# Graph network on one core: 10 of 26 edge columns by one-hot products on TensorE instead of 7, with their weight rows in two lots

## Chip, cores and metric

The kernel runs on one core of a Trainium2 chip. The metric is the device time of one execution in microseconds. PE is TensorE, PEld its weight loads, DVE is VectorE, ACT is ScalarE, POOL is GpSimd and SP is SyncE, which issues plain DMAs.

## What is computed

A graph of 12,500 nodes with 16 features and 412,500 edges, sorted by destination, goes through two blocks. The first has three edge-conditioned convolutions, the second one pass with a maximum.

```python
def _nnconv(x, src, dst, edge_attr, ew, eb, rw, rb):
    W = (edge_attr @ ew + eb).reshape(edge_attr.shape[0], x.shape[1], rw.shape[1])
    xj = x[src]
    msg = jnp.einsum('ei,eio->eo', xj, W)
    agg = jax.ops.segment_sum(msg, dst, num_segments=x.shape[0])
    return agg + x @ rw + rb
...
# block 1: layernorm, relu, then three _nnconv with batchnorm and relu between, a linear layer, residual
# block 2: layernorm, relu, then
    msg = inputs[src] * timestamp
    h = jax.ops.segment_max(msg, dst, num_segments=inputs.shape[0])
    return h @ W.T + b
```

## The kernel before, in words

**Tiling.** Each of the 128 partitions owns a stream of 3,224 consecutive edges, worked in 124 chunks of T = 26 columns, so a chunk is 26 x 128 edges. Two slots (SLOTS) alternate: the gather buffer `gathered` (G), `idx`, `attr`, `pe_attr`, `run`, `keys`, `hot_key` and `xe` exist twice. `edges` (L562) runs one pass over all chunks; it is called for three convolution layers and once for the maximum.

**Two ways to fetch the source rows.** Of the 26 columns, the first `tg = T - tp` are gathered by POOL, one indirect DMA per column (L467). For a convolution a table row holds 144 numbers (16 output features times 8 edge attributes and a bias, precomputed per node); for the maximum it holds 16. The last `tp` columns (TP_CONV = 7, TP_MAX = 8) are made by PE: ACT turns the keys of the source nodes into one-hot rows in four zones (`hot_zones`, L508: four Abs into `apart`, four Relu into `hot_key`; `not_near`, L530), PE multiplies them with the node table held in two parts (`pe_step`, L635: eight matmuls and a closing one with `near_mask`, L645, into one of four PSUM banks `pG`), and DVE takes the one row that is meant by a maximum (`pick`, L740, into `xe`). Step j uses bank j % 4, so it waits on `s_pick` for an earlier step's pick.

**From features to weight rows.** In a convolution the picked features need the 144-wide rows too: PE transposes `xe` (`pe_turn`, L648), ACT copies the result to `xeT` (`act_turn`, L702), and PE multiplies it by a block diagonal `edge_w` (`pe_product`, L655) in pieces of three columns.

**DVE's order in a chunk c** (`body`, L749), with c1 and c2 the next chunks: the product of the gathered rows with the edge attributes (L803), its sum over attributes (`total`, L800), the indices for the gathers of c2 (`pool_columns_read`, L773), the product of PE's rows with the attributes (L813), their sum, picks 4 and up of c1 (`next_picks`), pick 0 of c2, eight scans along the stream (L828), pick 1 of c2, eight scans, picks 2 and 3 of c2. **PE's order** (`pe_body`, L671): steps 4 to 6 of c1, steps 0 and 1 of c2, the transposition for c1, steps 2 and 3 of c2, the product for c1. **ACT's order** (`act_body`, L722): the attributes of c1 into `pA` and `pe_attr` (`act_factors`), the copy to `xeT`, nine zone operations for the chunk after c2. **SP** (`sp_body`, L597) loads keys and near keys once a slot's one-hot rows are made, then attributes, and stores the scanned chunk.

The gathers of c2 go to the buffer that chunk c has just given back, so a run of gathers belongs to the chunk after the next one, and chunk c1 reads rows that an earlier run fetched. In the opening of a pass the indices of the first two chunks are handed over together, so the first run has twice as many gathers.

## Time and profile before

| | us |
|---|---|
| median of 3 runs | 17216.25 (17206.6 to 17221.77) |
| the profiled execution | 17210.01 |
| its span, first to last instruction | 17208.1 |
| PE busy / POOL busy / DVE busy / ACT busy | 9142.1 / 9400.6 / 6814.2 / 4870.1 |
| granted TensorE clock, share of full | 0.708 |

The profiled execution lies 6 us under the median. A row of the trace's timeline gives the start in us from the span's start, the duration, the engine with the line, the operation, what it writes from what, how many instructions are merged, and in brackets the engine's idle time before it with what ended it. "issue" means that the engine waited for nothing that the profile shows, "remote" that a semaphore rose with no instruction found that had just ended.

### The profile page before, as it was taken

Reading aid. Unit: us, or ns where it says so; the run is one execution under the profiler, and the core shown is the slowest. Engines: PE = TensorE matmul, PEld = TensorE weight load, DVE = VectorE, ACT = ScalarE, POOL = GpSimd, SP = SyncE. Lnnn points to the kernel's source line nnn. Section 1 sums busy time; section 2 is a strip of 40 time slices with the busy share of each in tenths; the row PEclk is TensorE's granted clock in tenths of the full one; section 3 lists DMA queues with packets and bytes.
Section 4 is the critical chain, followed back from the end, with each engine's and each line's share of the span. In section 5 each row is a group of like instructions: output and inputs, shape, how many; then the busy total and the mean of one; then the engine's idle time right before and its main releaser. Section 6 shows DMA issues by size and latency. Waiting matters only on the chain.

```text
span 17208.1 us, 141150 instructions
## 1 busy us (share of the span) xinstructions
PE 9142.1 (53%) x35402; PEld 7250.8 (42%) x35402; DVE 6814.2 (40%) x15074; ACT 4870.1 (28%) x5919; POOL 9400.6 (55%) x9892
## 2 busy tenths in 40 slices
PE   3555555555255555555544555555555366666664
PEld 2444444444144444444433444444444355555553
DVE  3444444444344444444443444444444222222222
ACT  1222222222122222222222222222222233333332
POOL 4555555555645555555554555555555566666665
PEclk7777777677577777777766767777676677777776
DMA  3222222222122222222222222222222111111111
GB/s 71 66 68 65 66 67 66 66 67 67 35 74 66 68 65 66 67 66 66 67 58 63 67 66 66 67 66 66 67 67 64 27 33 32 33 31 32 33 32 22
DMA packets 656277, 988.74 MB, mean 57 GB/s; under 512 B 220256, under 2 KB 413057, under 8 KB 655992
## 3 DMA queue, kind: packets, MB, share of 16 engines
q0 software_dynamic: 316416, 549.56, 15.6%
q1 hardware_dynamic: 339832, 438.86, 8.4%
q8 instruction: 10, 0.16, 0.0%
q14 instruction: 19, 0.16, 0.0%
HBM read 858.23 MB, written 129.43 MB: 57 GB/s over the span
## 4 chain that ended last, share of the span: by engine, by line
another core or an unknown queue 26%; PE 25%; DVE 25%; issue 21%; POOL 1%; DMA 1%; DVEq 1%; ACT 0%; ACTq 0%; SPq 0%; POOLq 0%
PE pY L643 20%; DVE msg L800 9%; DVE gathered L225 8%; DVE run L828 5%; PE pY L645 3%; DVE xe L743 2%; POOL gathered L467 1%; PE pY L663 1%; DMA edge_w<-in_edge_w 0%; DVEq L193 0%; DMA conv_table<-rows 0%; DVEq L845 0%; PE pY L409 0%; DMA conv_w<-in_conv_w 0%
## 5 line engine op out<-in xcount | busy, mean ns | idle before, releaser
L643 PE MATMUL pY<-part,hot_key 128*128 128x400 f32 x28768 | 7983.1, 428 | 6473.9 <-issue 3653.9
L467 POOL DMA_INDIRECT gathered<-conv_table,idx x7068 | 6715.6, 950 | 6063.4 <-DVE idx L845 3866.9
L643 PEld LDWEIGHTS pY<-part,hot_key 128*128 128x128 f32 x28768 | 6572.4, 237 | 6967.8 <-issue 3910.5
L743 DVE TENSOR_REDUCE xe<-pY 128x16 f32<-128x400 f32 x3596 | 1973.4, 572 | 9463.7 <-remote 5664.1
L467 POOL DMA_INDIRECT gathered<-max_table,idx x2232 | 2119.5, 950 | 1389.9 <-DVE idx L845 697.7
L514 ACT ACTIVATE apart<-keys,zone_lane 128x1024 f16<-128x1024 f16 x1984 | 2167.7, 1140 | 636.4 <-PE pY L645 339.1
L519 ACT ACTIVATE hot_key<-apart 128x1024 fp32r<-128x1024 f16 x1984 | 1984.1, 1045 | 57.6 <-issue 49.4
L719 ACT COPY pT<-attr 128x152 f32<-128x152 f32 x372 | 107.7, 289 | 6480.7 <-DVEq L778 6443.4
L645 PE MATMUL pY<-near_mask,not_near 128*128 128x400 bf16 x3596 | 1484.5, 413 | 649.9 <-issue 649.7
L800 DVE TENSOR_REDUCE msg<-gathered 128x304 f32<-128x2736 f32 x744 | 1564.7, 2103 | 25.6
L828 DVE TENSOR_TENSOR_SCAN run<-same,run,msg 128x26 f32<-128x26 f32 x7936 | 1481.0, 261 | 1.4 <-DVE msg L800 0.8
L645 PEld LDWEIGHTS pY<-near_mask,not_near 128*128 128x128 bf16 x3596 | 396.0, 110 | 1709.8 <-issue 1709.8
L225 DVE TENSOR_TENSOR gathered<-gathered,pT 128x2432 f32<-128x2432 f32 x372 | 997.9, 2683 | 4.2
L708 ACT COPY xeT<-pT 112x128 f32<-112x128 f32 x372 | 99.4, 267 | 2383.8 <-issue 1394.6
L663 PE MATMUL pY<-edge_w,xeT 112*128 112x432 f32 x1488 | 608.7, 531 | 24.5 <-issue 22.9
L530 ACT ACTIVATE not_near<-nears,zone_lane 128x1024 bf16<-128x1024 f16 x496 | 564.0, 1137 | 0.0
L717 ACT COPY pT<-attr 128x26 f32<-128x26 f32 x124 | 22.9, 184 | 1821.9 <-DVEq L778 1806.4
L467 POOL DMA_INDIRECT gathered<-scanned,idx x392 | 374.9, 956 | 192.5 <-issue 123.7
L225 DVE TENSOR_TENSOR gathered<-pY,pe_attr 128x432 f32<-128x432 f32 x744 | 417.6, 603 | 3.1 <-issue 0.3
L663 PEld LDWEIGHTS pY<-edge_w,xeT 112*128 112x128 f32 x1488 | 280.1, 194 | 157.7 <-issue 155.2
L398 PE MATMUL pT<-ident,hs 128*113 128x128 f32 x70 | 28.2, 418 | 440.0 <-ACT hs L373 202.2
L1040 DVE COPY agg<-gathered 128x112 f32 x56 | 15.1, 270 | 480.2 <-DMA gathered<-scanned,idx 480.2
(119 smaller groups left out, 1590.3 us busy)
## 6 DMA issues: line engine op xcount, KB each, us to landing
keys<-key_rows SPq DMA_DIRECT2D x496, 256.0 KB
nears<-near_rows SPq DMA_DIRECT2D x496, 256.0 KB
gathered<-conv_table,idx POOLq DMA_INDIRECT x7068
scanned<-run SPq DMA_DIRECT2D x496, 208.0 KB
attr<-in_attr SPq DMA_DIRECT2D x372, 104.0 KB
gathered<-max_table,idx POOLq DMA_INDIRECT x2232
conv_table<-rows SPq DMA_DIRECT2D x42, 504.0 KB, 3.2
gathered<-scanned,idx POOLq DMA_INDIRECT x392
```

The source lines that it names most:

```text
L225: return e.tensor_tensor(out, a, b, op)
L467: e.indirect_dma_start(out=G[s][:, t, 0:width], out_offset=None, in_=table[:, :], in_offset=bass.IndirectOffsetOnAxis(ap=idx[s][:, t:t + 1 ...
L514: e.activation(apart[k][:, :], keys[s][:, :], ACT.Abs, bias=zone_lane[:, z:z + 1]).then_inc(s_abs.sem, 1)
L519: e.activation(hot_key[s][:, z, :], apart[k][:, :], ACT.Relu, bias=1.0, scale=-1.0).then_inc(s_abs.sem, 1)
L530: e.activation(not_near[s][:, :], nears[s][:, :], ACT.Abs, bias=zone_lane[:, ZONES:ZONES + 1], scale=FAR).then_inc(s_hotk[s].sem, 1)
L643: e.matmul(pG[bank], hot_key[s][:, z, at:at + P], part[:, z * NEAR:(z + 1) * NEAR, :], start=(z == 0 and k == 0), stop=False)
L645: e.matmul(pG[bank], not_near[s][:, at:at + P], near_mask[:, :, :], start=False, stop=True).then_inc(s_gath.sem, 1)
L663: ins = e.matmul(pE[q][:, 0:m * ROW], xeT[:, :], edge_w[:, k * ROW:(k + m) * ROW], start=True, stop=True)
L719: e.copy(pA[:, 0:tg * EF], attr[s][:, 0:tg, :].rearrange("p t f -> p (t f)"))
L743: e.tensor_reduce(xe[s][:, j * D:(j + 1) * D], pG[j % BANKS].rearrange("p (r d) -> p d r", d=D), AX.X, ALU.max).then_inc(s_pick.sem, 1)
L800: return mark(e.tensor_reduce(msg[:, a:b, :].rearrange("p t d -> p (t d)"), g[:, a:b, :].rearrange("p t (d f) -> p (t d) f", f=FB), AX.X, ...
L828: ins = e.tensor_tensor_scan(run[s][:, :, d], flags, msg[:, :, d], run[1 - s][:, T - 1, d:d + 1], ALU.add if is_max else ALU.mult, ALU.max ...
```

## The change

TP_CONV goes from 7 to 10 and TP_MAX from 8 to 11, so POOL gathers 16 columns a chunk instead of 19 in a convolution and 15 instead of 18 in the maximum pass. The keys, one-hot rows and zone operations widen from 1,024 to 1,408 elements (TP_KEYS * 128). The ten columns' features are transposed, copied and multiplied in two lots of five (`half` 0 and 1), each with its own wait and in two pieces of three and two columns, into the first two banks of `pY[0]`. DVE's multiplication of lot 0 of chunk c1 stands in the body of chunk c, between the scans; that of lot 1 stays in its own chunk. The picks of c1 are spread over DVE's body, one or two at a time, and picks 1 to 3 of c2 stand at its end. In the maximum pass the bodies of DVE and PE have the same new order without the lots. ACT copies `pe_attr` before `pA` and turns both lots before it begins the zone operations.

```diff
@@ -25,8 +25,11 @@
...
 PER_BANK = 512 // CW
-TP_CONV, TP_MAX = 7, 8
+TP_CONV, TP_MAX = 10, 11
 TP_KEYS = max(TP_CONV, TP_MAX)
+TH = TP_CONV // 2
+LOTS = ((0, TH), (TH, TP_CONV))
+PIECES = [(k, min(3, TH - k)) for k in range(0, TH, 3)]
 ZONES = 4
...
@@ -38,7 +41,7 @@
...
 assert EPAD >= E and E > (P - 1) * STREAM and GROUPS * GB == NB and GROUPS % SLOTS == 0
-assert CHUNKS % SLOTS == 0 and CHUNKS <= P and ZONES * NEAR >= NB and TP_KEYS * D <= P and TP_CONV >= HEAD + 2
+assert CHUNKS % SLOTS == 0 and CHUNKS <= P and ZONES * NEAR >= NB and TH * D <= P and 2 * TH == TP_CONV >= HEAD + 5
 assert W0 * W1 * W2 == EPAD and STREAM % W2 == 0
...
@@ -144,7 +147,7 @@
...
 
-        pE = [pY[0][:, 0, 0:3 * ROW], pY[0][:, 1, 0:3 * ROW], pT[0][:, P:P + 2 * ROW]]
+        pE = pY[0]
         pA = pT[1]
...
@@ -562,13 +566,12 @@
...
             tg = T - tp
-            lots = [(k, min(3, tp - k)) for k in range(0, tp, 3)]
             iters = CHUNKS // SLOTS
...
                 c.n for c in (s_gath, s_pick, s_xt, s_xeT, s_prod, s_abs))
-            b_fac, b_mul = s_factors.n, s_multiplied.n
+            b_fac, b_pefac, b_mul = s_factors.n, s_pe_factors.n, s_multiplied.n
             loaded = slots(sem, f"s_attr_{name}")
...
@@ -645,22 +648,23 @@
...
 
-            def pe_turn(e, c):
+            def pe_turn(e, c, half):
                 if is_max:
...
 
-                gate(e, "pe", s_pick, number(c) * tp + (tp + b_pick))
-                e.transpose(pT[0][0:tp * D, 0:P], xe[c[1]][:, 0:tp * D], ident[:, :]).then_inc(s_xt.sem, 1)
-
-            def pe_product(e, c):
+                a, b = LOTS[half]
+                gate(e, "pe", s_pick, number(c) * tp + (b + b_pick))
+                e.transpose(pT[0][0:TH * D, 0:P], xe[c[1]][:, a * D:b * D], ident[:, :]).then_inc(s_xt.sem, 1)
+
+            def pe_product(e, c, half):
                 if is_max:
...
 
-                gate(e, "pe", s_xeT, number(c) + (1 + b_xeT))
-
-                gate(e, "pe", s_multiplied, number(c) + b_mul)
-                for q, (k, m) in enumerate(lots):
-                    ins = e.matmul(pE[q][:, 0:m * ROW], xeT[:, :], edge_w[:, k * ROW:(k + m) * ROW],
+                gate(e, "pe", s_xeT, number(c) * 2 + (half + 1 + b_xeT))
+
+                gate(e, "pe", s_multiplied, number(c) * 2 + (half + b_mul))
+                for q, (k, m) in enumerate(PIECES):
+                    ins = e.matmul(pE[:, q, 0:m * ROW], xeT[:, :], edge_w[:, k * ROW:(k + m) * ROW],
                                    start=True, stop=True)
...
@@ -669,17 +673,23 @@
...
             def pe_body(e, c1, c2):
-                for j in range(HEAD, tp):
+                for j in range(HEAD, HEAD + 3):
+                    pe_step(e, c1, j)
+                pe_turn(e, c1, 0)
+                pe_step(e, c1, HEAD + 3)
+                pe_product(e, c1, 0)
+                for j in range(HEAD + 4, tp):
                     pe_step(e, c1, j)
...
                         pe_step(e, c2, j)
-                pe_turn(e, c1)
+                pe_turn(e, c1, 1)
                 if c2 is not None:
-                    for j in range(2, HEAD):
-                        pe_step(e, c2, j)
-                pe_product(e, c1)
+                    pe_step(e, c2, 2)
+                pe_product(e, c1, 1)
+                if c2 is not None:
+                    pe_step(e, c2, 3)
 
...
@@ -699,29 +709,34 @@
...
 
-            def act_turn(e, c):
+            def act_turn(e, c, half):
                 if is_max:
...
 
-                gate(e, "act", s_xt, number(c) + (1 + b_xt))
-                gate(e, "act", s_prod, number(c) + b_prod)
-                e.copy(xeT[:, :], pT[0][0:tp * D, 0:P]).then_inc(s_xeT.sem, 1)
+                gate(e, "act", s_xt, number(c) * 2 + (half + 1 + b_xt))
+                gate(e, "act", s_prod, number(c) * 2 + (half + b_prod))
+                e.copy(xeT[:, :], pT[0][0:TH * D, 0:P]).then_inc(s_xeT.sem, 1)
 
...
 
-                gate(e, "act", s_multiplied, number(c) + b_mul)
                 if is_max:
+                    gate(e, "act", s_multiplied, number(c) + b_mul)
                     e.copy(pA[:, 0:T], attr1[s]).then_inc(s_factors.sem, 1)
                 else:
-                    e.copy(pA[:, 0:tg * EF], attr[s][:, 0:tg, :].rearrange("p t f -> p (t f)"))
-                    e.copy(pe_attr[s][:, :, 0:EF], attr[s][:, tg:T, :]).then_inc(s_factors.sem, 1)
+
+                    gate(e, "act", s_multiplied, number(c) * 2 + (b_mul - 1))
+                    e.copy(pe_attr[s][:, :, 0:EF], attr[s][:, tg:T, :]).then_inc(s_pe_factors.sem, 1)
+                    gate(e, "act", s_multiplied, number(c) * 2 + b_mul)
+                    e.copy(pA[:, 0:tg * EF], attr[s][:, 0:tg, :].rearrange("p t f -> p (t f)")
+                           ).then_inc(s_factors.sem, 1)
 
...
                 act_factors(e, c1)
-                act_turn(e, c1)
+                act_turn(e, c1, 0)
+                act_turn(e, c1, 1)
                 if c3 is not None:
...
@@ -743,8 +758,22 @@
...
 
-            MARKS = 2 if is_max else 4
+            MARKS = 2 if is_max else 3
             base = [0]
+
+            def lot_product(e, c, half):
+                i, s = c
+                if half == 0:
+                    gate(e, "dve", s_pe_factors, number(c) + (b_pefac + 1))
+
+                gate(e, "dve", s_prod, number(c) * 2 + (half + 1 + b_prod))
+                g4 = G[s][:, :, :].rearrange("p t (d f) -> p t d f", f=FB)
+                for q, (k, m) in enumerate(PIECES):
+                    at = LOTS[half][0] + k
+                    ins = tt(e, g4[:, tg + at:tg + at + m, :, :],
+                             pE[:, q, 0:m * ROW].rearrange("p (t d f) -> p t d f", d=D, f=FB),
+                             pe_attr[s][:, at:at + m, :].unsqueeze(2).to_broadcast([P, m, D, FB]), ALU.mult)
+                ins.then_inc(s_multiplied.sem, 1)
 
...
@@ -762,7 +791,7 @@
...
                     for j in js:
-                        if c1 is not None:
+                        if c1 is not None and j < tp:
                             pick(e, c1, j)
...
@@ -774,10 +803,16 @@
...
 
-                def all_read():
-                    e.sem_inc(s_multiplied.sem, 1)
-                    e.sem_inc(s_free[s].sem, 1)
-
+                def scans(a, b):
+                    for d in range(a, b):
+                        ins = e.tensor_tensor_scan(run[s][:, :, d], flags, msg[:, :, d],
+                                                   run[1 - s][:, T - 1, d:d + 1],
+                                                   ALU.add if is_max else ALU.mult,
+                                                   ALU.max if is_max else ALU.add)
+                        if d == D - 1:
+                            ins.then_inc(s_run[s].sem, 1)
+
+                flags = same[:, bass.ds(n * T, T)]
                 gate(e, "dve", s_factors, n + (b_fac + 1))
...
@@ -785,12 +820,14 @@
...
                     pool_columns_read()
+                    next_picks(4)
 
...
                                   by[:, tg:T, :], ALU.mult))
+                    next_picks(5)
                     need(m_p)
-                    all_read()
+                    e.sem_inc(s_multiplied.sem, 1)
                 else:
...
@@ -806,34 +843,28 @@
...
                     pool_columns_read()
-
-                    gate(e, "dve", s_prod, n + (1 + b_prod))
-                    for q, (k, m) in enumerate(lots):
-                        at = tg + k
-                        ins = tt(e, g4[:, at:at + m, :, :],
-                                 pE[q][:, 0:m * ROW].rearrange("p (t d f) -> p t d f", d=D, f=FB),
-                                 pe_attr[s][:, k:k + m, :].unsqueeze(2).to_broadcast([P, m, D, FB]), ALU.mult)
-                    m_p = mark(ins)
-                    need(m_p)
+                    next_picks(4)
+                    lot_product(e, c, 1)
+                    next_picks(5)
+
+                    gate(e, "dve", s_multiplied, n * 2 + (b_mul + 2))
                     m_tp = total(tg, T)
                     need(m_tp)
-                    all_read()
-
-                next_picks(*range(HEAD, tp))
+                e.sem_inc(s_free[s].sem, 1)
+
+                next_picks(6)
+                gate(e, "dve", s_runfree[s], i + b_rf[s])
+                scans(0, 4)
+                next_picks(7)
+                scans(4, 8)
+                next_picks(8)
+                if not is_max and c1 is not None:
+                    lot_product(e, c1, 0)
+                scans(8, 12)
+                next_picks(*range(9, tp))
                 head_picks(0)
-
-                gate(e, "dve", s_runfree[s], i + b_rf[s])
-                flags = same[:, bass.ds(n * T, T)]
-                for d in range(D):
-                    ins = e.tensor_tensor_scan(run[s][:, :, d], flags, msg[:, :, d],
-                                               run[1 - s][:, T - 1, d:d + 1],
-                                               ALU.add if is_max else ALU.mult,
-                                               ALU.max if is_max else ALU.add)
-                    if d == D - 1:
-                        ins.then_inc(s_run[s].sem, 1)
-                    if d % 8 == 7:
-                        head_picks(1 + d // 8)
-                head_picks(3)
+                scans(12, 16)
+                head_picks(1, 2, 3)
 
...
@@ -853,6 +884,8 @@
...
                     pick(e, (0, 0), j)
+                    if j == 8 and not is_max:
+                        lot_product(e, first, 0)
                 for j in range(HEAD):
```

## Rows read from the trace of the kernel before

**Rows 1.** The page's chain that ended last, by engine.
```profile
another core or an unknown queue 26%; PE 25%; DVE 25%; issue 21%; POOL 1%; DMA 1%; DVEq 1%; ACT 0%; ACTq 0%; SPq 0%; POOLq 0%
```

**Rows 2.** Busy time by stage: first layer's chunks, maximum pass (us, busy, instructions, clock, DMA).
```profile
307.90:4454.10 4146.20, 2246.39 (x8576) 1768.63 (x8575) 1834.22 (x3686) 1198.11 (x1465) 2204.17 (x2319) 0.71 0.26 66
...
13631.80:17050.90 3419.10, 2129.90 (x8802) 1756.52 (x8801) 981.19 (x3318) 1124.54 (x1213) 2085.44 (x2196) 0.74 0.16 32
```

**Rows 3.** Groups by line, 62 chunks of layer one: busy, mean ns, idle before.
```profile
L467 POOL DMA_INDIRECT gathered<-conv_table,idx x1178 | 1119.9, 951 | 981.2 <-DVE idx L845 640.9 <-issue 340.3
...
L514 ACT ACTIVATE apart<-keys,zone_lane 128x1024 f16<-128x1024 f16 x248 | 271.0, 1140 | 12.2 <-issue 12.2
L519 ACT ACTIVATE hot_key<-apart 128x1024 fp32r<-128x1024 f16 x248 | 247.6, 1044 | 2.2 <-issue 1.4 <-ACT hot_key L519 0.7
L743 DVE TENSOR_REDUCE xe<-pY 128x16 f32<-128x400 f32 x434 | 237.6, 571 | 1160.9 <-remote 700.4 <-PE pY L645 234.0 <-issue 206.1
L800 DVE TENSOR_REDUCE msg<-gathered 128x304 f32<-128x2736 f32 x62 | 186.2, 3003 | 2.1
...
L800 DVE TENSOR_REDUCE msg<-gathered 128x112 f32<-128x1008 f32 x62 | 74.6, 1203 | 2.1
```

**Rows 4.** Timeline of one chunk of the first layer.
```profile
2002.58 2.69 DVE L225 TENSOR_TENSOR gathered<-gathered,pT 128x2432 f32<-128x2432 f32 x1
...
2009.47 0.94 POOL L467 DMA_INDIRECT gathered<-conv_table,idx  x1 [10.37 <-DVE idx L845]
...
2012.12 3.04 PE L643 MATMUL pY<-part,hot_key 128*128 128x400 f32 x8 [7.50 <-DVE xe L743]
...
2018.36 1.70 PE L643 MATMUL pY<-part,hot_key 128*128 128x400 f32 x8
2018.53 0.57 DVE L743 TENSOR_REDUCE xe<-pY 128x16 f32<-128x400 f32 x1 [1.01 <-issue]
...
2021.55 0.34 PE L645 MATMUL pY<-near_mask,not_near 128*128 128x400 bf16 x1
...
2028.18 0.57 DVE L743 TENSOR_REDUCE xe<-pY 128x16 f32<-128x400 f32 x1 [7.66 <-issue]
...
2032.05 0.95 POOL L467 DMA_INDIRECT gathered<-conv_table,idx  x1 [0.30 <-issue]
...
2035.96 0.57 DVE L743 TENSOR_REDUCE xe<-pY 128x16 f32<-128x400 f32 x1 [7.21 <-remote]
2036.45 2.68 DVE L225 TENSOR_TENSOR gathered<-gathered,pT 128x2432 f32<-128x2432 f32 x1
```

**Rows 5.** Timeline of one chunk of the maximum pass.
```profile
14025.06 0.94 POOL L467 DMA_INDIRECT gathered<-max_table,idx  x1 [5.74 <-DVE idx L845]
...
14032.75 0.34 PE L645 MATMUL pY<-near_mask,not_near 128*128 128x400 bf16 x1
...
14050.51 1.06 DVE L743 TENSOR_REDUCE xe<-pY 128x16 f32<-128x400 f32 x2 [9.91 <-remote]
```

**Rows 6.** Timeline of the second layer's opening, a run of 38 gathers.
```profile
4783.32 0.95 POOL L467 DMA_INDIRECT gathered<-conv_table,idx  x1 [76.54 <-SPq L446]
...
4817.32 0.27 ACT L708 COPY xeT<-pT 112x128 f32<-112x128 f32 x1 [31.98 <-remote]
...
4836.80 1.06 DVE L743 TENSOR_REDUCE xe<-pY 128x16 f32<-128x400 f32 x2 [22.56 <-remote]
```

**Rows 7.** Timeline of the second layer's last run of gathers and last chunk.
```profile
8946.55 0.94 POOL L467 DMA_INDIRECT gathered<-conv_table,idx  x1 [10.19 <-DVE idx L845]
...
8967.36 0.57 DVE L743 TENSOR_REDUCE xe<-pY 128x16 f32<-128x400 f32 x1 [6.48 <-remote]
...
8979.00 3.25 PE L663 MATMUL pY<-edge_w,xeT 112*128 112x432 f32 x4 [0.52 <-ACT xeT L708]
```

**Rows 8.** Busy time in two stretches of the chunk of rows 4; columns as rows 2.
```profile
2018.40:2028.50 10.10, 8.27 (x42) 6.74 (x41) 2.31 (x10) 9.37 (x10) 7.66 (x9) 1.00 0.30 80
2028.60:2035.80 7.20, 1.48 (x3) 0.39 (x2) 0.15 (x1) 0.00 (x0) 3.48 (x4) 0.50 0.48 124
```

More of the change, by code:

```diff
@@ L94, in build @@
         row_first = sb("row_first", [P, W0], I32)
-        edge_w = sb("edge_w", [TP_CONV * D, TP_CONV * ROW])
+        edge_w = sb("edge_w", [TH * D, TH * ROW])
         stat = sb("stat", [P, NB])
@@ L131, in build @@
         xe = slots(sb, "xe", [P, TP_KEYS * D])
-        xeT = sb("xeT", [TP_CONV * D, P])
+        xeT = sb("xeT", [TH * D, P])
         dst = G[1][:, :, :].rearrange("p t c -> p (t c)")[:, 0:STREAM].bitcast(I32)
@@ L176, in build @@
         s_factors = sem("s_factors")
+        s_pe_factors = sem("s_pe_factors")
         s_multiplied = sem("s_multiplied")
@@ L313, in build @@
         s_pick.n = BANKS
-        credits("dve", "vector", [s_multiplied])
-        s_multiplied.n = 1
+        credits("dve", "vector", [s_multiplied] * 2)
+        s_multiplied.n = 2
         credits("act", "scalar", [s_abs] * 2)
@@ L868, in edges @@
             bump(s_factors, CHUNKS)
-            bump(s_multiplied, CHUNKS)
+            bump(s_multiplied, CHUNKS if is_max else 2 * CHUNKS)
             for cc in (s_gath, s_pick):
@@ L873, in edges @@
                 for cc in (s_xt, s_xeT, s_prod):
-                    bump(cc, CHUNKS)
+                    bump(cc, 2 * CHUNKS)
+                bump(s_pe_factors, CHUNKS)
         def parts_of_h():
@@ L1261 @@
         conv_w.append(diagonal(GB, block, CW, bias))
-        edge_w.append(diagonal(TP_CONV, block[:, :ROW], ROW, bias[:ROW])[:-1])
+        edge_w.append(diagonal(TH, block[:, :ROW], ROW, bias[:ROW])[:-1])
     lin_w = np.stack([diagonal(GB, f["L0_gnn_pred_w"], D, f["L0_gnn_pred_b"]),
```

## Prediction

> **What bounds the kernel now.** First the page's chain by engine: PE, DVE, "issue" and an unknown queue have about a quarter each [rows 1]. No engine is the bound; something passes between them. The windows by stage say the same: a convolution chunk takes 4146.20 / 124 = 33.4 us, of which PE is busy 18.1, DVE 14.8, POOL 17.8; a chunk of the maximum pass takes 27.6 us, PE 17.2, POOL 16.8 [rows 2]. So the question is what the chunk waits for. The groups by line name the place: DVE's picks are preceded by 1160.9 us of idle in one layer, 700.4 ended by "remote", and POOL's gathers by 640.9 us of waiting for DVE's indices [rows 3]. POOL waits for DVE, DVE for something else.
>
> The timeline of one chunk shows it [rows 4]. POOL starts 19 gathers at 2009.47, 1.25 us apart, the last at 2032.05. PE ends step (c2,3) with the matmul at 2021.55 (+0.34). DVE picks its row only at 2035.96, 14 us later. An earlier pick is prompt (2018.53, right behind its step), the next waits 7.66 us on "issue". In the same stretch PE, with work ready, makes 3 matmuls in 7.2 us, after 42 in the 10.1 us before [rows 8]. So from about 9 us after a run's first gather the other engines move by fits, until 26.5 us after it (2035.96 - 2009.47), 3.0 us behind the end of the last gather. I call this the held stretch, and its end t_e. What holds them the rows don't say; that it goes with the run of gathers they do: in the maximum pass, with 18 gathers, it ends 25.4 us after the first (14050.51 - 14025.06), for a step that was over at 14033.09 [rows 5]; in the opening of a layer, with 38, after 53.5 us, and ACT's copy to xeT is held too, behind 31.98 us of idle [rows 6].
>
> The period follows: t_e 26.5, the late pick 0.5, then m_g (2.69), its sum (3.00) and the indices until the next first gather, 2009.47 - 2002.58 = 6.89: 33.9 us. In the maximum two picks (1.06) and some 1.5 us: 28.0. Both fit [rows 2].
>
> **The change, part by part.** *Three gathers fewer.* 3 x 1.25 = 3.76 us off POOL's run [rows 4]. If t_e keeps its distance from the last gather it comes at 22.7. By proportion to the number of gathers it is 26.5 x 16/19 = 22.3; by the opening, whose 19 further gathers cost 27.0 us or 1.42 each, 22.2. The low bound is the last run of a layer, where no key load and no zone work stands beside the gathers: the last head pick came 20.8 us after the first gather instead of 26.5 [rows 7]; less 3.76 that is 17.0. The longest value is the old one, 26.5 (a rival below). I take 21.3, nearer to the ordinary chunk, and for the maximum 21.2 (25.4 less 3.76 is 21.6).
>
> *Shorter m_g and total over 16 columns.* 2.69 x 3/19 = 0.42 and 3.00 x 3/19 = 0.47 off the path between late pick and next gather: 6.89 becomes 6.0; in the maximum 1.6 becomes 1.5. Nothing covers these, so all of it counts.
>
> *Openings.* 32 instead of 38 gathers (30 instead of 36): 6 x 1.25 = 7.5 us, four times: -30 us.
>
> *Three more steps on PE.* One step is 3.04 us at granted clock 0.50 (the 1.2 GHz level) and 1.70 at 1.00 (2.4 GHz) [rows 4, 8]; 27 matmuls, 5.1 to 9.1 us a chunk. PE's 18.1 busy us become about 26 of 33: there is room, but only if PE isn't held; beside the run's first nine us and the six between pick and gather there is enough for the three steps. Cost nothing there; without that cover 5.1 to 9.1.
>
> *Three more picks,* 3 x 0.57 = 1.7 us on DVE, and 10/7 of the sum over PE's columns, 1.20 to 1.72 [rows 3]: behind the indices, in front of or inside the held stretch, where DVE idles over 14 us a chunk. Nothing; 2.2 us if they came after t_e.
>
> *Wider zone operations.* Four of 1140 and four of 1044 ns are 8.7 us [rows 3], times 1408/1024 is 12.0, some 13 with the ninth. They stand behind both copies to xeT on ACT, and the second copy now comes about t_e (next point), so they run from t_e into the next run. Queued behind them are the next chunk's factors, which the next m_g does not need (they were copied the chunk before), and then its first copy to xeT, wanted about 1 us after the next first gather. t_e + 13 is some 0 to 1 us behind that: 0 to 0.7 us, and I take 0. Key loads grow from 256 to 352 KB a tile (the tile is 128 x 1024 of two bytes, [rows 3]) and are issued behind the zone work, so early in a run rather than late; nothing on the path, except as below.
>
> *Two lots.* This is the part that costs. Before, the transposition needed only picks made at the start of DVE's body, and stood ahead of the held stretch; copy and product were out of the way. Now lot 1 needs pick 9 of c1, which on DVE follows six picks, two lot products, a sum and twelve scans: about 10 us after the first gather, past the onset. If the transposition is seen late as other steps are, ACT copies only at t_e, and on PE the product of lot 1 stands ahead of step (c2,3). After t_e there then follow in series: copy and two handovers 0.6 (copy 0.27 in [rows 6]); the product, 720 columns: four matmuls of 432, with 864 columns in two passes, took 3.25 cold [rows 7], so 2.7 cold and half of it, 1.35, at the upper clock, middle 2.0, with its start 2.3; step (c2,3), 1.7 to 3.0, middle 2.3; its pick 0.6. Sum 5.8, where before the pick alone stood (0.5). The second transposition is one matmul more, under 0.34 us [rows 4].
>
> PE has been slow or idle just before t_e, and there the granted clock was 0.50, while the busy stretch before had 1.00 [rows 8]. So the tail's clock is open: at the lower level it is 0.6 + 2.7 + 3.0 + 0.6 = 6.9, at the upper 4.3, and I stay in the middle. The Trainium skill ("TensorE: Matmul & The Clock Gate", section "HAM oscillation — how this bites in real kernels") says that a TensorE which idles between bursts is throttled again and starts each burst slow; this chunk's clock agrees (0.50 in the held stretch). By that rule the whole tail would be at 1.2 GHz and the period 34.2, by a warm tail 31.6.
>
> *Sum.* Convolution: 21.3 + 5.8 + 6.0 = 33.1 against 33.9: -0.8 x 366 (122 runs of one chunk in three layers) = -293. Maximum: no lots, but three more steps between the run's start and (c2,3), and the onset is earlier there, so a bank is given back late, and a few picks and two steps come behind t_e: 21.2 + 0.6 + 2.7 + 2.1 + 0.6 + 1.5 = 28.7 against 28.0, +0.75 x 122 = +92. Openings -30. Together -231 on the profiled execution's 17210.01: 16,980; the 6 us to the median are inside the rounding. With t_e and clock at their bounds the convolution's period is 31.6 to 34.8, the maximum's 27.5 to 30: 16,280 to 17,750.
>
> **Rivals.** *R1, only the gathers count (faster).* The held stretch hides the tail: lot 1's transposition still gets through before the onset (the prompt pick at 2018.53 was 9.1 us after the first gather, [rows 4]), so product and (c2,3) are ready at t_e. Then 22.7 + 1.0 + 6.0 = 29.7 in a convolution, -4.2 x 366, and about 24.1 in the maximum, -3.8 x 122: 15,180; with some tail left up to 16,200. Against it: DVE's row of work in front of pick 9.
>
> *R2, PE's chain falls behind t_e (slower).* Place: steps (c1,8) and (c1,9). They end at best 5.2 and 6.8 us after the first gather (three steps, a transposition and a product at the upper clock), at the lower clock past 9. If one of them is over later than the onset, pick 9 and pick 0 of c2 wait for t_e, banks are not given back, and (c2,1), (c2,2), product and (c2,3) run serially behind it: with one of the extra steps left, some 2.3 more than my tail, 35.4 us, +1.5 x 366 and +1 x 122: 17,850; with both and their picks, 11.0 instead of 5.8: 38.3, +4.4 x 366 + 2 x 122: 19,030. It decides from the point where (c1,9) ends more than 9 us after the first gather. For it: the first step in a run was cold (3.04, [rows 4]); PE stalls after a number of matmuls, and there are 27 more; key loads move to the run's start. Against: PE can work in the six us ahead of the run, which it idles away now.
>
> *R3, the stretch is not shortened (slower).* It is set by what all engines ask for together, not by the gathers; t_e stays 24 to 26.5 and the tail comes on top: 35.8 to 38.3, 17,900 to 19,000. For it: the run without key loads ended 5.7 us earlier with the same 19 gathers [rows 7]. Against: 18, 19 and 38 gathers give 25.4, 26.5 and 53.5.
>
> **How the numbers follow.** Forecast 0.50, R1 0.16, R2 0.22, R3 0.12. Less than 0.2% (34 us) a measurement can't tell from no change. Of the forecast's own range about two thirds lie below that, a quarter above: 0.33 faster, 0.04 same, 0.13 slower; with the rivals 0.49, 0.04, 0.47. The range goes from 15,600 (R1 with a little tail) to 18,750 (most of R2 and R3) and leaves out some 0.06 below and 0.12 above.
>
> **What would show it.** First gather to last: 18.8 us instead of 22.6. From first gather to the last late pick: 21.3 plus 5 to 6 in the forecast, 22.7 in R1, 30 and more in R2. The second copy to xeT: at t_e with a long idle ended by "remote" (forecast), or ahead of 10 us (R1). In R2 the picks 8 or 9 of c1 have the long idle. In R3 the copy comes 24 us or more after the first gather. Zone work ending behind the next first gather by over 1 us, with the next lot 0 copy waiting for it, would break my zero there. I am wrong altogether if PE is no longer slow in the stretch, or if POOL's gathers stand further than 1.25 us apart.

## The result: 3.5% slower, and the profile after

The changed kernel takes 17819.39 us (median of 8 runs, 17804.96 to 17831.4) against 17219.08 for the kernel before: a ratio of 1.035 (95% interval 1.0338 to 1.0361). The forecast was 16,980, a gain; the time lies inside the forecast's range, but it is a loss. The profiled execution spans 17849.4 us, 641.3 more than before.

Where the time came from is read from the same windows as [rows 2], by stage: first layer, maximum pass.

```profile
313.95:4582.36 4268.41, 2927.50 (x12258) 2381.20 (x12256) 2016.59 (x4179) 1563.84 (x1587) 1848.62 (x1952) 0.83 0.24 63
14010.45:17692.29 3681.84, 2614.06 (x12139) 2265.59 (x12137) 1200.15 (x3687) 1464.02 (x1217) 1729.64 (x1830) 0.82 0.16 35
```

Each layer's chunks take some 122 us longer (4268.41 - 4146.20; the other two +121 and +124), the maximum pass 263 us (3681.84 - 3419.10): 630 of the 641. PE has 43% more instructions in a layer and a higher granted clock (0.83, was 0.71); POOL is busy for less (1848.62, was 2204.17). So the gathers did get shorter, and something else took more than that back. The page's chain by engine, beside [rows 1], says of what kind:

```profile
another core or an unknown queue 45%; PE 27%; DVE 14%; issue 11%; ACT 2%; DMA 1%; POOL 1%; DVEq 1%; ACTq 0%; SPq 0%; POOLq 0%
```

Nearly half of the chain, where it was 26%, now waits for a signal behind which the profile finds no instruction that had just ended. The groups by line over the first 60 chunks of layer one (columns as [rows 3]) name the waiter: it is ACT's copy to xeT.

```profile
L758 DVE TENSOR_REDUCE xe<-pY 128x16 f32<-128x400 f32 x598 | 335.4, 569 | 1091.5 <-remote 695.5 <-PE pY L648 369.8 <-issue 17.3
...
L718 ACT COPY xeT<-pT 80x128 f32<-80x128 f32 x119 | 30.8, 259 | 1219.7 <-remote 1202.7 <-issue 17.1
```

In the kernel before, "remote" was none of that copy's waits in the 62 chunks of [rows 3]:

```profile
L708 ACT COPY xeT<-pT 112x128 f32<-112x128 f32 x62 | 16.6, 267 | 389.2 <-issue 241.5 <-PE pT L653 147.6
```

The timeline of one convolution chunk, as [rows 4]:

```profile
2028.07 0.94 POOL L471 DMA_INDIRECT gathered<-conv_table,idx  x1 [15.94 <-DVE idx L876]
...
2033.98 0.34 PE L648 MATMUL pY<-near_mask,not_near 128*128 128x400 bf16 x1
...
2040.12 0.57 DVE L758 TENSOR_REDUCE xe<-pY 128x16 f32<-128x400 f32 x1 [4.64 <-remote]
...
2040.74 3.03 PE L646 MATMUL pY<-part,hot_key 128*128 128x400 f32 x8 [4.77 <-issue]
...
2043.93 0.42 PE L657 MATMUL pT<-ident,xe 128*80 128x128 f32 x1
...
2046.85 0.94 POOL L471 DMA_INDIRECT gathered<-conv_table,idx  x1 [0.30 <-issue]
...
2050.94 0.26 ACT L718 COPY xeT<-pT 80x128 f32<-80x128 f32 x1 [21.71 <-remote]
...
2051.33 2.76 PE L667 MATMUL pY<-edge_w,xeT 80*128 80x432 f32 x4 [4.52 <-ACT xeT L718]
...
2053.47 3.12 PE L646 MATMUL pY<-part,hot_key 128*128 128x400 f32 x8
...
2056.82 0.57 DVE L758 TENSOR_REDUCE xe<-pY 128x16 f32<-128x400 f32 x1 [5.02 <-PE pY L648]
2057.41 2.29 DVE L229 TENSOR_TENSOR gathered<-gathered,pT 128x2048 f32<-128x2048 f32 x1
...
2063.46 0.94 POOL L471 DMA_INDIRECT gathered<-conv_table,idx  x1 [15.67 <-DVE idx L876]
```

Read it as a sum. The first gather to the copy of lot 1: 2050.94 - 2028.07 = 22.87 us; this is t_e, and the transposition that the copy waits for ended at 2044.35 by the trace. Copy to m_g: 6.47 us, in series the product (2.76, of which the step's start hides 0.6), step (c2,3) (2053.47 to 2056.8) and its pick. m_g to the next first gather: 6.05. Together 35.39 us; the median over all convolution chunks is 35.42, the mean 34.69 (before 33.89 and 33.69). The mean is lower mainly because in 51 of the 366 ordinary runs POOL pauses for 2.26 us behind the first gather; such a chunk takes about 31.5 us. What makes POOL pause was not tried.

And one of the maximum pass, as [rows 5]:

```profile
15003.73 0.94 POOL L471 DMA_INDIRECT gathered<-max_table,idx  x1 [11.78 <-DVE idx L876]
...
15024.97 1.54 DVE L758 TENSOR_REDUCE xe<-pY 128x16 f32<-128x400 f32 x3 [8.61 <-remote]
...
15033.00 0.57 DVE L758 TENSOR_REDUCE xe<-pY 128x16 f32<-128x400 f32 x1 [1.08 <-PE pY L648]
...
15035.15 0.94 POOL L471 DMA_INDIRECT gathered<-max_table,idx  x1 [12.97 <-DVE idx L876]
```

The stretch ends 21.24 us after the first gather, but behind it come three steps, one after the other, the last picked at 15033.00, so this chunk takes 31.42 us (median of the pass 30.30, before 27.98).

### The profile page after: what moved, and what is told of

Its sections match the earlier page's. It is cut to its first block, busy times and chain, and to the rows that moved or that the text cites. A ratio compares the mean times of both kernels' runs of the same rounds, so it can differ in the third digit from the quotient of the medians.

```text
span 17849.4 us, 176059 instructions
## 1 busy us (share of the span) xinstructions
PE 11751.7 (66%) x49910; PEld 9662.3 (54%) x49910; DVE 7584.7 (42%) x16934; ACT 6325.0 (35%) x6291; POOL 7956.6 (45%) x8404
## 4 chain that ended last, share of the span: by engine, by line
another core or an unknown queue 45%; PE 27%; DVE 14%; issue 11%; ACT 2%; DMA 1%; POOL 1%; DVEq 1%; ACTq 0%; SPq 0%; POOLq 0%
PE pY L646 18%; DVE gathered L229 6%; PE pY L667 5%; DVE msg L837 5%; PE pY L648 3%; DVE xe L758 1%; ACT xeT L718 1%; DVE run L808 1%; POOL gathered L471 1%; ACT hot_key L523 0%; DMA edge_w<-in_edge_w 0%; DMA conv_table<-rows 0%; DVEq L197 0%; ACT not_near L534 0%
## 5 line engine op out<-in xcount | busy, mean ns | idle before, releaser
L646 PE MATMUL pY<-part,hot_key 128*128 128x400 f32 x40672 | 10041.2, 404 | 2375.4 <-issue 1730.6
L646 PEld LDWEIGHTS pY<-part,hot_key 128*128 128x128 f32 x40672 | 8591.2, 219 | 2765.6 <-issue 1894.6
L471 POOL DMA_INDIRECT gathered<-conv_table,idx x5952 | 5634.7, 947 | 7496.1 <-DVE idx L876 5526.4
L758 DVE TENSOR_REDUCE xe<-pY 128x16 f32<-128x400 f32 x5084 | 2853.3, 570 | 9336.1 <-remote 5587.7
L518 ACT ACTIVATE apart<-keys,zone_lane 128x1408 f16<-128x1408 f16 x1984 | 2797.9, 1457 | 2331.5 <-remote 1982.2
L667 PE MATMUL pY<-edge_w,xeT 80*128 80x432 f32 (+1 forms) x2976 | 1537.1, 655 | 2237.0 <-ACT xeT L718 2025.5
L523 ACT ACTIVATE hot_key<-apart 128x1408 fp32r<-128x1408 f16 x1984 | 2609.3, 1362 | 0.0
L837 DVE TENSOR_REDUCE msg<-gathered 128x256 f32<-128x2304 f32 x744 | 1560.9, 2098 | 12.9
L229 DVE TENSOR_TENSOR gathered<-gathered,pT 128x2048 f32<-128x2048 f32 x372 | 848.9, 2282 | 2.9
L534 ACT ACTIVATE not_near<-nears,zone_lane 128x1408 bf16<-128x1408 f16 x496 | 720.3, 1452 | 0.0
```

Of the source, the lines that this page charges most:

```text
L229: return e.tensor_tensor(out, a, b, op)
L471: e.indirect_dma_start(out=G[s][:, t, 0:width], out_offset=None, in_=table[:, :], in_offset=bass.IndirectOffsetOnAxis(ap=idx[s][:, t:t + 1 ...
L518: e.activation(apart[k][:, :], keys[s][:, :], ACT.Abs, bias=zone_lane[:, z:z + 1]).then_inc(s_abs.sem, 1)
L523: e.activation(hot_key[s][:, z, :], apart[k][:, :], ACT.Relu, bias=1.0, scale=-1.0).then_inc(s_abs.sem, 1)
L534: e.activation(not_near[s][:, :], nears[s][:, :], ACT.Abs, bias=zone_lane[:, ZONES:ZONES + 1], scale=FAR).then_inc(s_hotk[s].sem, 1)
L646: e.matmul(pG[bank], hot_key[s][:, z, at:at + P], part[:, z * NEAR:(z + 1) * NEAR, :], start=(z == 0 and k == 0), stop=False)
```

## Experiments

Periods are from one m_g to the next, from each run's trace; ratios are to the kernel before on the same chip (it took 17344.72 us beside product_last, max_8, wide_keys and conv_8, 17219.08 beside the changed kernel, 17209 to 17210 beside the others). On the first of these chips periods are some 0.7% longer for that alone. few_gathers, half_rows and light_pe leave out work, were run once each, and are read for the held stretch only.

| run | conv. chunk, mean (median) | max. chunk, mean | ratio to before |
|---|---|---|---|
| before | 33.69 (33.89) | 27.80 | 1 |
| changed | 34.69 (35.42) | 29.93 | 1.035 |
| product_last | 33.61 (33.29) | 30.56 | 1.0062 |
| max_8 | 34.71 (35.45) | 28.50 | 1.0228 |
| wide_keys | 33.98 (34.15) | 28.01 | 1.0013 |
| conv_8 | 32.36 (32.49) | 28.02 | 0.9661 |
| zones_between | 35.95 (36.93) | 27.81 | 1.0559 |
| split_zones | 32.17 (31.27) | 27.81 | 0.9662 |
| split_banks | 31.95 (31.29) | 27.81 | 0.9644 |
| banks | 34.70 (35.43) | 29.74 | 1.0355 |

**product_last: is it the tail in series?**

```diff
                     pe_step(e, c2, 2)
+                    pe_step(e, c2, 3)
                 pe_product(e, c1, 1)
-                if c2 is not None:
-                    pe_step(e, c2, 3)
```

> The changed kernel with PE's product of lot 1 moved behind step (c2,3), nothing else. Theory (serial tail): in the changed kernel the copy to xeT comes 22.9 us after the first gather, then product (2.8 us), step (c2,3) (3.4 us) and its pick follow one after the other; with the product last, (c2,3) runs ahead of the end of the held stretch and only its pick is left. A convolution chunk then takes 22.9 + some 1.2 of picks + 6.05 = 30.2 us instead of 34.7 (mean): -4.5 x 366, total about 16,200 us. Rival (PE's chain): with the product last, PE starts steps (c1,4) to (c1,9) later against the next run's gathers, pick 9 falls into the held stretch, and the period stays at 34 to 38 us: 17,600 to 19,000. Rival (product's place plays no part): 17,820.

Ratio 1.0062 (1.0045 to 1.0079): most of the loss is gone, but only a third of the gain that I expected came. The timeline of two chunks shows why.

```profile
2025.18 0.94 POOL L471 DMA_INDIRECT gathered<-conv_table,idx  x1 [14.27 <-DVE idx L875]
...
2048.26 0.26 ACT L717 COPY xeT<-pT 80x128 f32<-80x128 f32 x1 [19.88 <-remote]
...
2049.16 1.53 DVE L757 TENSOR_REDUCE xe<-pY 128x16 f32<-128x400 f32 x3
2050.60 2.28 DVE L229 TENSOR_TENSOR gathered<-gathered,pT 128x2048 f32<-128x2048 f32 x1
...
2056.64 0.94 POOL L471 DMA_INDIRECT gathered<-conv_table,idx  x1 [11.72 <-DVE idx L875]
...
2059.28 1.45 ACT L534 ACTIVATE not_near<-nears,zone_lane 128x1408 bf16<-128x1408 f16 x1
...
2060.98 0.26 ACT L717 COPY xeT<-pT 80x128 f32<-80x128 f32 x1
...
2065.91 0.57 DVE L757 TENSOR_REDUCE xe<-pY 128x16 f32<-128x400 f32 x1 [3.96 <-PE pY L648]
```

In the first chunk the copy comes 23.1 us after the first gather, three picks stand ready, and the chunk takes 31.46 us, 4 less than in the changed kernel. But the zone work that begins at the copy ends at 2060.73, 4.1 us behind the next first gather (2056.64), and the copy of lot 0 stands behind it. Pick 8 comes 9.3 us after the gather, pick 9 falls into the held stretch, and that chunk takes 36.1 us; 173 of 369 chunks are over 33.5. So two things were in series: the product, shown here, and, as soon as the chunk is short, the zone work, the term that I had put at zero, as this timeline suggests and split_zones below tests.

**few_gathers, half_rows, light_pe: what ends the held stretch?** Half of the gathers (DVE's wait for them is halved too); all gathers, each for half of the partitions; all gathers, with a third of PE's matmuls in a step.

```diff
-got = pool_gather(name, table, width, tg, iters, ready)
+got = pool_gather(name, table, width, tg // 2, iters, ready)
```
```diff
+k = P if steps == GB else P // 2
...
-out=G[s][:, t, 0:width], ... ap=idx[s][:, t:t + 1]
+out=G[s][0:k, t, 0:width], ... ap=idx[s][0:k, t:t + 1]
```
```diff
-for z in range(ZONES):
+for z in range(1):
```

> The changed kernel with half of the gathers left out (8 of 16 in a convolution, 7 of 15 in the maximum; the other columns keep old rows). Theory (the end goes by the number of gathers, 1.41 us each): the held stretch is over 11.4 us after the first gather; then PE's ten steps, two products and DVE's order bound the chunk, 21 to 26 us in a convolution, total 12,500 to 14,500. Rival (PE's matmuls and the key loads set it): the second copy stays later than 18 us after the first gather, chunks of 30 us or more.

> The changed kernel with every gather of the four passes fetching rows for partitions 0 to 63 only, so half of the rows that POOL gathers are left out; as many gathers, all else as changed. Theory D (the held stretch ends when the transfers of the run are through, 1.41 us a gather of 128 rows): the second copy to xeT comes earlier than 22.9 us after the first gather, bounded by POOL's own issuing, at about 20 us or less, and the convolution period falls by 2 us or more. Rival P (the end goes by POOL's instructions, whatever they fetch): the copy stays at 22.9 and the period at 34.7 to 35.4.

> The changed kernel with two of the eight one-hot matmuls of every step left out but two, so a step is 3 matmuls instead of 9 (three of the four zones are left out). Theory (what PE has ended is only seen late while gathers run): the second copy to xeT stays at 22.9 us after the first gather and only the step behind it is shorter, 35.4 becomes about 33. Rival (PE really works slower in the stretch and the copy waits for its backlog): with a third of the matmuls the copy comes at 15 us or earlier and the period is 27 us or less.

Times 13238.44, 18031.44 and 15286.72 us, against 17209.21. Timelines, in this order; first few_gathers:

```profile
2029.03 0.94 POOL L471 DMA_INDIRECT gathered<-conv_table,idx  x1 [13.91 <-DVE idx L876]
...
2037.81 0.94 POOL L471 DMA_INDIRECT gathered<-conv_table,idx  x1 [0.30 <-issue]
...
2040.39 1.06 DVE L758 TENSOR_REDUCE xe<-pY 128x16 f32<-128x400 f32 x2 [3.57 <-remote]
```

half_rows:

```profile
2029.07 0.90 POOL L472 DMA_INDIRECT gathered<-conv_table,idx  x1 [12.07 <-DVE idx L877]
...
2051.59 0.57 DVE L759 TENSOR_REDUCE xe<-pY 128x16 f32<-128x400 f32 x1 [6.47 <-PE pY L649]
2051.89 0.26 ACT L719 COPY xeT<-pT 80x128 f32<-80x128 f32 x1 [21.66 <-remote]
```

light_pe:

```profile
2003.11 0.95 POOL L471 DMA_INDIRECT gathered<-conv_table,idx  x1 [9.38 <-DVE idx L876]
...
2012.13 0.26 ACT L718 COPY xeT<-pT 80x128 f32<-80x128 f32 x1 [7.86 <-issue]
...
2025.69 0.58 DVE L758 TENSOR_REDUCE xe<-pY 128x16 f32<-128x400 f32 x1 [11.40 <-remote]
...
2032.33 0.95 POOL L471 DMA_INDIRECT gathered<-conv_table,idx  x1 [9.45 <-DVE idx L876]
```

With 8 gathers the stretch ends 11.4 us after the first (2040.39 - 2029.03), as expected, and the chunk is 25.95 us on the mean. With half the rows a gather it ends where it did, at 22.5 (pick) and 22.8 (copy), and the chunk stays at 34.95: theory D in the form that rows or bytes set the end falls. The pages of the changed kernel and of half_rows say what was not varied, the packets of the gathers' queue (number, MB, share):

```profile
q0 software_dynamic: 268800, 464.14, 12.1%
...
q0 software_dynamic: 268800, 237.10, 7.3%
```

A gather makes as many packets with half the rows, only smaller, and POOL issues them at nearly the same pace: the last starts 18.1 us after the first, was 18.8. The last packet of a run ends 0.8 us earlier (20.2 us after the first gather, was 21.0, medians) and the copy doesn't follow it. But whether the end goes by packets or by POOL's instructions, this run can't separate.

With a third of the matmuls the last pick still comes at 22.6, so a backlog of PE's work isn't it either. But here I was wrong on the copy: it comes at 9.0 us, since pick 9 and the transposition are through before the stretch sets in. That chunk, 29.2 us (mean 29.7), is my rival R1 as it was worked out (29.7), got by leaving out work that the kernel needs.

**banks: or is it PE's stall in front of the transposition?** With ten columns and bank j mod 4, step (c2,1) waits for pick 9, two steps earlier.

```diff
-bank = j % BANKS
+bank = (j if is_max else 2 * s + j) % BANKS
```

> The changed kernel with that numbering of the banks alone. Theory (the second copy to xeT waits for the end of the held stretch at 22.9 us and product and step (c2,3) follow it in series, whenever (c2,1) and (c2,2) ran): no change, period 35.4, mean 34.7, a ratio of 1.03 to 1.04 to the kernel before. Rival (PE's stall of 4.8 us ahead of step (c2,1), which waits for pick 9, is what costs): the transposition gets through before the end of the stretch, 2 us a chunk or more are gained, a ratio of 0.99 or below.

Ratio 1.0355 (1.0337 to 1.0372), the median chunk 35.43: no change, as the theory had it. Its timeline is the cleanest view of the hold:

```profile
2025.45 0.94 POOL L471 DMA_INDIRECT gathered<-conv_table,idx  x1 [15.91 <-DVE idx L876]
...
2036.05 0.31 PE L657 MATMUL pT<-ident,xe 128*80 128x128 f32 x1 [1.05 <-issue]
...
2048.31 0.26 ACT L718 COPY xeT<-pT 80x128 f32<-80x128 f32 x1 [21.70 <-remote]
```

The transposition is 5 us earlier against its first gather (10.6, was 15.9), and the copy comes at 22.86, as in the changed kernel: ACT waited 12 us for something that PE had ended by the trace.

**max_8: the maximum pass.**

```diff
-TP_CONV, TP_MAX = 10, 11
+TP_CONV, TP_MAX = 10, 8
```

> The changed kernel with TP_MAX back at 8 (18 gathers, eight steps in the maximum pass), TP_CONV 10 as changed; keys are 1,280 wide. Theory (three more steps behind the end of the held stretch cost the maximum its 263 us): the maximum's chunk goes back from 29.9 to 27.8 us, the total to about 17,560. Rival (the new order of picks between the scans costs it): the maximum's chunk stays at 29 us or more with eight steps, 17,700 or above. Rival (wider keys cost it): half way, about 17,690.

The pass falls to 28.50 us a chunk, not to the 27.8 expected, on a chip whose maximum chunk is 28.02 with the old order of picks (conv_8; 28.01 with keys 1,408 wide, wide_keys). So the new order of picks costs 0.5 us of the pass's 2.1, since with it three picks stand behind t_e, where the kernel before has two [rows 5], and the three columns the rest, by subtraction.

```profile
14595.72 1.54 DVE L758 TENSOR_REDUCE xe<-pY 128x16 f32<-128x400 f32 x3 [5.80 <-remote]
```

**wide_keys and conv_8: the terms alone, in the old order.**

```diff
-TP_KEYS = max(TP_CONV, TP_MAX)
+TP_KEYS = 11
```
```diff
-TP_CONV, TP_MAX = 7, 8
+TP_CONV, TP_MAX = 8, 8
```

> The kernel before with keys, one-hot rows and zone operations 1,408 elements wide instead of 1,024; 7 and 8 columns as before, so the rest of the width is made and not read. Theory (wider zone work is hidden and the end of the held stretch goes by the number of gathers): within 35 us of the kernel before, 17,219. Rival (what the engines and key loads ask for sets the end of the held stretch): it comes at least 1 us later a chunk, +488 us, 17,700 or above.

> The kernel before with TP_CONV 8 instead of 7: one gather fewer and one step more in a convolution, one lot, the old order; the maximum pass is as before. Theory (held stretch ends 1.41 us per gather after its start, and the tail behind it is one pick as before): end at 25.4 instead of 26.5 to 26.8, m_g and sum 0.3 us shorter, -1.4 to -1.7 us x 366: 16,600 to 16,710. Rival (one more step pushes step (c2,3) behind the end of the held stretch): 1.7 to 3.0 us come on top, 17,220 to 17,700. Rival (the end doesn't go by gathers): -0.3 x 366, 17,110.

Wider keys and zones cost a ratio of 1.0013 (1.0003 to 1.0022), inside the 35 us: they are hidden there, beside the run. One gather fewer and one step more in the old order gives 0.9661 (0.9645 to 0.9678), -592 us: the last pick comes 25.35 us after the first of 18 gathers, the shortening that I had expected, and nothing but that pick stands behind it.

```profile
2001.06 0.95 POOL L467 DMA_INDIRECT gathered<-conv_table,idx  x1 [10.11 <-DVE idx L845]
...
2026.41 0.57 DVE L743 TENSOR_REDUCE xe<-pY 128x16 f32<-128x400 f32 x1 [2.38 <-remote]
...
2033.49 0.94 POOL L467 DMA_INDIRECT gathered<-conv_table,idx  x1 [10.21 <-DVE idx L845]
```

**zones_between, split_zones, split_banks: take the zone work out of the way too.** All three have the product last, and eight columns with the old order of picks in the maximum pass. The first has the zone work between ACT's two copies, the second half of it behind the next copy of lot 0, the third adds the banks.

```diff
 act_turn(e, c1, 0)
-act_turn(e, c1, 1)
 if c3 is not None:
     gate(e, "act", s_gath, number(c1) * tp + (tp + b_gath))
     hots_begin(e, keyed, *c3, b_abs)
     hots_end(e, *c3, b_abs)
+act_turn(e, c1, 1)
```
```diff
 act_turn(e, c1, 0)
+hots_end(e, *begun, b_abs)
 act_turn(e, c1, 1)
 ...
     hots_begin(e, keyed, *c3, b_abs)
-    hots_end(e, *c3, b_abs)
```

> The changed kernel with three edits: the product of lot 1 behind step (c2,3); on ACT the zone operations between the two copies to xeT instead of behind both; eight columns in the maximum pass with the picks in the order of the kernel before. Theory (with the product last, the 13 us of zone work that begin at the end of the held stretch delay the next copy of lot 0 and so pick 9 of every second chunk; begun ahead of the second copy they are over by then): every convolution chunk takes 31.4 us as every second one did with the product last, the maximum 28.0; against the kernel before -2.5 x 366, a ratio of 0.945 to 0.95. Rival (the alternation has another cause, or the zone work now delays the second copy): chunks of 33.5 us on the mean or more, a ratio of 0.99 or above.

> The changed kernel with the product of lot 1 behind step (c2,3), with the second half of a slot's zone operations (two zones and the near row) moved behind the next chunk's copy of lot 0 on ACT, and with eight columns and the old order of picks in the maximum pass. Theory (in the run with the product last, every second chunk was long because 13 us of zone work, begun when the held stretch ended, stood ahead of the next copy of lot 0): with 5 us ahead of it instead of 13 that copy is prompt, every convolution chunk takes about 31.4 us and the maximum's 28.0; against the kernel before a ratio of 0.945 to 0.955. Rival (the long chunks come from PE's own chain, steps (c1,8) and (c1,9) falling behind the onset whatever ACT does): the mean stays at 33.5 us or more, a ratio of 0.98 or above.

> The kernel of split_zones with PE's banks numbered on through the chunks (bank = (2 * slot + j) mod 4), so that each step waits for the pick four steps earlier; with j mod 4 and ten columns, step (c2,1) waits for pick 9 of c1, two steps earlier. If the bank's wait matters: chunks that are long in split_zones lose the one or two steps that run behind a late pick 9, 1 to 4 us each, and the mean falls by 0.5 us or more. If only the transposition's wait for pick 9 matters: within 0.3 us of split_zones.

zones_between is the worst of all, 1.0559 (1.0541 to 1.0577). Zone work may begin when PE has ended the last step of c1; ACT now waits for that signal inside the held stretch, and the copy of lot 1 waits behind:

```profile
2027.29 0.94 POOL L471 DMA_INDIRECT gathered<-conv_table,idx  x1 [15.72 <-DVE idx L887]
2030.49 0.95 POOL L471 DMA_INDIRECT gathered<-conv_table,idx  x1 [2.26 <-issue]
...
2052.08 2.61 ACT L518 ACTIVATE apart<-keys,zone_lane 128x1280 f16<-128x1280 f16 x2 [17.37 <-remote]
...
2062.99 0.24 ACT L717 COPY xeT<-pT 80x128 f32<-80x128 f32 x1
```

In this run, one of those in which POOL pauses behind the first gather, the zone work begins 24.8 us after that gather and the copy comes 35.7 us after it; the changed kernel has the copy at 22.9.

I had overlooked that this wait is for PE as well. split_zones is 0.9662 (0.9645 to 0.9678), faster than before and than the changed kernel; the copy of lot 0 is prompt (2003.93, 0.9 us behind its gather) and the chunk takes 30.1 us:

```profile
2003.03 0.94 POOL L471 DMA_INDIRECT gathered<-conv_table,idx  x1 [11.54 <-DVE idx L892]
2003.93 0.26 ACT L717 COPY xeT<-pT 80x128 f32<-80x128 f32 x1
...
2033.16 0.94 POOL L471 DMA_INDIRECT gathered<-conv_table,idx  x1 [10.42 <-DVE idx L892]
```

Its median is the 31.3 that the theory gives, but 89 of 369 chunks still take over 33.5 us, so the ratio misses the 0.945 to 0.955. In those the medians are 10.0 us from the first gather to pick 8 and 22.6 to pick 9, in the others 5.3 and 11.4: the steps (c1,8) and (c1,9) fall into the held stretch, as the rival had it. What makes them late there was not tried. split_banks, 0.9644 (0.9628 to 0.966), can't be told from it: its chunk is 0.22 us shorter, within the 0.3 that I had named for the case that the banks don't matter.

## Why the prediction was wrong

**The mechanism stood in the convolutions; two of its sizes, one count and the term for the openings did not.** Copy, product and step (c2,3) in series behind t_e are what the timeline shows, and product_last takes the product out of that series. By stage, -293, +92 and -30 us were forecast for convolutions, maximum and openings; +367, +263 and +11 came.

- *"I take 21.3" for t_e in a convolution.* It was 22.9, +1.6. The value that I worked out first, the old distance from the last gather, gave 22.7, and the proportion 22.2 to 22.3. I was drawn down by the run at a layer's end [rows 7], which has no zone work and is not this case. The ends now known are 11.4 us for 8 gathers, 21.2 for 15, 22.8 for 16, 25.35 for 18, and 26.5 for 19 [rows 4]: 1.41 us a gather.
- *"I stay in the middle" on the tail's clock: 5.8 us.* It was 6.47, +0.7, nearly the 6.9 of the lower level. The step made the difference: 3.3 us where 2.3 was put, while the product held it up by 2.1, about as the sum had it. The window over product and step (columns as [rows 2]) shows a clock of 0.55, near the lower level (1.2 GHz).

```profile
2051.30:2056.85 5.55, 5.52 (x15) 4.24 (x16) 0.53 (x3) 5.42 (x5) 0.00 (x0) 0.55 0.00 0
```

PE had worked until 2046.81 and waited 4.52 us for the copy. The Trainium skill ("TensorE: Matmul & The Clock Gate", section "HAM oscillation — how this bites in real kernels") has a TensorE that idled between bursts start the next one throttled; this trace agrees, product 2.76 us where the same product took 1.38 in the run's busy part (2029.66).
- With 6.05 from m_g to the gather (predicted 6.0), 33.1 + 1.6 + 0.7 = 35.4: the ordinary chunk. In a convolution the step from gain to loss is only these two terms, since the gain was 0.8; the shorter chunks behind POOL's pause, which the prediction didn't have, bring the mean back to +1.0.
- *"A few picks and two steps come behind t_e" in the maximum.* t_e was right (21.2). Three steps came behind it in the chunk shown, 8.0 us from the first of the held picks to the last, where 5.4 was put; the order of picks alone costs 0.5 (max_8). The mean is 29.9 instead of 28.7.
- *Openings, -30.* From first gather to first m_g the four openings are 3 us shorter together. In layer two the longest wait of a pick ends 43.7 us after the first of 32 gathers (4962.44 - 4918.77), 53.5 after the first of 38 before; but steps stand behind it too, and m_g begins 53.5 us after that gather, 54.5 before. The other 14 us lie between the passes, where the changed kernel is longer; why was not tried.
- *Zone work at 0 to 0.7 us, "I take 0".* True at 35.4 us a chunk, where it ends 0.3 us ahead of the next first gather (2027.74, 2028.07 in the changed kernel's trace); false at 31.5, where it ends 4.1 us behind. A cover has to be checked at the period that is hoped for.
- *R2* came near in total (17,850) and was not what happened: (c1,9) ended 6.25 us after the first gather (2034.32), well within my 9 us, and its pick, for which DVE was ready at 2035.5, still came at 12.05. So the onset that I read from the prompt picks of [rows 4] was no threshold; yet (c2,1) and (c2,2) ran before t_e. *R3* falls by conv_8 and few_gathers. *R1* was light_pe's case.
- The 33.4 and 27.6 us a chunk that stand at the prediction's start divide the windows of [rows 2] by 124 where they hold 123 periods: 33.7 and 27.8. The sum starts from 33.9 and 28.0 and does not use them.

**What stays open:** what holds PE's signals. It is not the rows fetched (half_rows), nor PE's work (light_pe); it goes with the number of POOL's gathers, and so with that of their packets. Whether the signal is late, or PE's instructions truly end later than their modelled ends, the traces can't tell. The count isn't all: a layer's last run of 19 gathers held its last pick only to 20.8 us [rows 7], and behind POOL's pause the second copy comes at 15.5 us (median). Open too are that pause in every seventh run and what starts the long chunks left in split_zones.

## To carry to other kernels

A saving on one engine arrives only if what stands behind its end stays as short as it was: conv_8, with one gather saved and a pick behind, gains 592 us, the change, with three saved and a copy, a product and a step behind, loses 600. Before moving a step behind a late signal, list what its queue holds behind it, and price PE's work there at the lower clock if PE will have waited, as here. And look at every cover again at the shorter period.

## What was not expected of the hardware

What PE has ended by the trace is seen by DVE and ACT up to 14 us later while POOL gathers (2021.89 and 2035.96 in [rows 4]; 12 us in banks). In ordinary chunks this lasts until about 1.41 us per gather after the first, whether a gather fetches 128 or 64 rows (22.9 and 22.8 us for 16) and whether a row has 16 numbers or 144 (21.2 us for 15, 22.9 for 16). The other way no such delay shows: in the same stretch PE begins step (c2,1) at 2040.74, 0.05 us behind the pick that it waits for. ACT's own zone work isn't held either: in the kernel before it runs through the stretch, 9.37 us busy in 10.1 [rows 8].
